# Cross attention on one core: three PSUM banks for each kind of scores instead of four and two, and the small results moved to the projections' bank

**Trace summary.** One profiled execution on the slowest core, in us unless ns is written; L12 is line 12 of the kernel. 1 busy time (PEld: TensorE's weight loads), 2 busy tenths in 40 slices (PEclk: granted clock), 3 DMA queues, 4 the chain that ended last, 5 costly groups with the idle time before them and its releaser, 6 DMA issues. The chain is left out here.

```text
span 2768.2 us, 95705 instructions
## 1 busy us (share of the span) xinstructions
PE 2516.4 (91%) x29950; PEld 2005.2 (72%) x29951; DVE 1814.5 (66%) x5178; ACT 1735.1 (63%) x6375; POOL 1396.5 (50%) x2914
## 2 busy tenths in 40 slices
PE   7999997899999999969888869999999799999995
PEld 6888886566666666648667757888888688888884
DVE  3555565566666666655333447888888488888886
ACT  4666664355555555412555647888888578888883
POOL 2333332233333333336676446777777266666664
PEclk9999999799999999979999989999999899999997
DMA  6323233111111111113232211111111111111100
GB/s 157 99 82 88 81 88 78 39 44 44 44 41 45 40 45 39 31 56 104 71 78 73 66 58 46 52 51 51 51 48 43 33 29 33 33 30 30 31 27 10
DMA packets 270160, 151.37 MB, mean 55 GB/s; under 512 B 51776, under 2 KB 263744, under 8 KB 270016
## 3 DMA queue, kind: packets, MB, share of 16 engines
q1 hardware_dynamic: 261312, 131.57, 17.8%
q0 software_dynamic: 8704, 17.97, 1.8%
HBM read 92.52 MB, written 48.51 MB: 51 GB/s over the span
## 5 line engine op out<-in xcount | busy, mean ns | idle before, releaser
L1576 ACT ACTIVATE pr<-psT 120x512 f32<-120x512 f32 (+1 forms) x512 | 277.9, 595 | 302.7 <-PE psT L1483 302.7
L1186 ACT ACTIVATE pr<-psS,small 128x128 f32<-128x128 f32 x1024 | 365.9, 383 | 96.0 <-DVE small L1257 93.4
L1621 DVE TENSOR_REDUCE small<-psS 128x4 f32<-128x992 f32 x256 | 303.5, 1186 | 93.4 <-PE psS L1487 93.4
L1473 PE MATMUL psT<-cross_Qm,cross_xf 32*120 32x512 f32 (+1 forms) x1024 | 307.4, 643 | 48.0 <-DVE cross_xoT L1669 43.5
L1186 ACT ACTIVATION_READ_ACCUMULATOR pr<-psS,small 128x1 f32 x1024 | 226.2, 221 | 0.0
L2163 POOL DMA_INDIRECT results<-experts_ob,experts_xb x144 | 138.5, 962 | 116.3 <-ACT experts_ob L1983 103.2
L1257 DVE TENSOR_REDUCE small<-psS 128x8 f32<-128x1024 f32 x128 | 156.8, 1225 | 61.6 <-PE psS L1151 61.6
L1478 PE MATMUL psS<-cross_xf,cross_Qm 32*128 32x248 f32 x1024 | 194.0, 430 | 0.9 <-DVE small L1621 0.9
L2103 DVE SCALAR_TENSOR_TENSOR experts_bgh<-experts_bth,psS 128x256 f32<-128x256 f32 x144 | 60.7, 421 | 199.1 <-ACT experts_bth L1975 199.1
L955 POOL TENSOR_SCALAR pr<-pr,small 128x120 f32<-128x120 f32 x512 | 179.1, 366 | 23.9 <-DVE small L909 23.9
L813 ACT ACTIVATE pr<-psS,small 128x120 f32<-128x120 f32 x512 | 178.6, 389 | 5.4 <-DVE small L928 5.4
(11 more groups left out here) (318 smaller groups left out, 7763.4 us busy)
## 6 DMA issues: line engine op xcount, KB each, us to landing
self_parts<-results SPq DMA_DIRECT2D x64, 192.0 KB, 2.4
slots<-blank SPq DMA_DIRECT2D x18, 520.0 KB, 4.7
experts_xb<-slots SPq DMA_DIRECT2D x144, 65.0 KB, 1.9
self_near<-in_x SPq DMA_DIRECT2D x128, 64.0 KB, 1.9
between<-self_xo SPq DMA_DIRECT2D x128, 64.0 KB, 1.6
cross_x<-between SPq DMA_DIRECT2D x128, 64.0 KB, 1.8
cross_res<-between SPq DMA_DIRECT2D x128, 64.0 KB, 1.8
self_x<-in_x SPq DMA_DIRECT2D x64, 64.0 KB, 1.8
```

Source lines behind the costliest of these rows:

```text
L1186: last = act.activation(pr[e.slot % 4][:, cols], K.S[e.slot % 2][:, cols], ACT.Exp, bias=nmax[e.slot % 4][:, n:n + 1], accum_out=tot[k.slo ...
L1473: pe.matmul(T[0:size, 512 * n:512 * n + 512], xf[t.slot][rows(g), every][:, places[ck]], Qm[t.slot][rows(g), :], start=True, stop=False)
L1576: act.activation(PT[k][0:sizes[ck], half], T[0:sizes[ck], half], ACT.Exp).then_inc(exped, 1)
L1621: dve.tensor_reduce(out, src, AX.X, ALU.max, negate=True).then_inc(maxed, 1)
```

**Starting point.**

- time, median of 3 runs (lowest to highest): 2766.59 us (2761.22 to 2768.04)
- the profiled execution: its time, its span: 2770.02 us, 2768.2 us
- first and last start of a T matmul of this stage (line 1473): 505.1 us, 1185.2 us
- TensorE busy, share of the span: 91%
- in 600 to 1100 us, granted clock: 1.00 in each 100 us
- in 600 to 700 us, busy: PE, DVE, ACT, POOL: 90.19, 68.27, 51.79, 36.03 us

**Computes.**

```python
# x1: 64 sequences, 128 queries; x2: fside, 128 keys; memory_k = memory_v = ctx, 120 keys
H, D = 16, 8
q = (x1 @ Wq + bq).reshape(Bn, Nq, H, D).transpose(0, 2, 1, 3)
k = concatenate([x2 @ Wk + bk, memory_k], axis=1)      # 248 keys
v = concatenate([x2 @ Wv + bv, memory_v], axis=1)
attn = softmax(einsum('bhqd,bhkd->bhqk', q, k) * D ** -0.5, axis=-1)
out = einsum('bhqk,bhkd->bhqd', attn, v).reshape(Bn, Nq, 128) @ Wp + bp
x = layernorm(x + out)
```

**Modification.** The four S banks become one tensor. In this stage three of them hold S and the fourth goes to T, which then has three banks as well. The eight halves of a step take the banks by `turn`, 0 1 2 0 1 2 0 1, for both kinds. `before` names the half that had the bank last, and `seen` how many of the step's maxima instructions must be done before that half's bank is free. The maxima stay one instruction for a round where its two banks adjoin; round 1 has banks 2 and 0 and takes two, so a step has five. NB, the logits and xoT now go to W0 in place of S[0]: NB is made ahead of round 1 instead of behind it, and the others between rounds 1 and 2 as before. On VectorE, the scaling of the weighted sums goes ahead of the bias of v, and the copies of logits and xoT go behind the maxima of round 1.

```diff
-    K.S = [K.ctx.enter_context(K.nc.psum_tensor(f"psS{i}", [P, 1024], F32)) for i in range(2)]
+    K.SS = K.ctx.enter_context(K.nc.psum_tensor("psS", [P, 2048], F32))
+    K.S = [K.SS[:, 0:1024], K.SS[:, 1024:2048]]
     K.T = K.ctx.enter_context(K.nc.psum_tensor("psT", [P, 1024], F32))
...
     places = (slice(0, CTX), slice(CTX, CTX + P))
-    S, T = K.S, K.T
+    S = [K.SS[:, 512 * i:512 * i + 512] for i in range(3)]
+    T = [K.T[:, 0:512], K.T[:, 512:1024], K.SS[:, 1536:2048]]
+    turn = (0, 1, 2, 0, 1, 2, 0, 1)
+    before = (6, 7, 5, 0, 1, 2, 3, 4)
+    seen, most = (1, 1, 2, 3, 4, 4, 5, 5), 5
     W0, W1 = K.W[2], K.W[3]
...
                     size = sizes[ck]
-                    if t.live:
-                        need(pe, nb_sb, t.done())
-                    if c.live:
-                        if r == 0:
-                            need(pe, masked, c.done())
-                            need(pe, qk_sb, c.done(2))
-                        need(pe, maxed, c.done(R, r - 1) if r >= 2 else (c - 1).done(R, r + 3))
-                        if r == 2:
-                            need(pe, nb_sb, (c - 1).done())
-                            need(pe, turned_sb, (c - 5).done())
+                    if c.live and r == 0:
+                        need(pe, masked, c.done())
+                        need(pe, qk_sb, c.done(2))
                     for n in range(2):
-                        g = tg[n]
+                        h = 2 * r + n
+                        g, to = tg[n], T[turn[h]]
                         if t.live:
-                            need(pe, exped, t.done(2 * R, 2 * k - 1 + n) if k else (t - 1).done(2 * R, 2 * R - 1 + n))
-                            pe.matmul(T[0:size, 512 * n:512 * n + 512],
-                                      xf[t.slot][rows(g), every][:, places[ck]], Qm[t.slot][rows(g), :],
+                            h0 = before[h]
+                            of, k0, _, _, _, _ = round_of(c if h0 < h else c - 1, h0 // 2)
+                            need(pe, exped, of.done(2 * R, 2 * k0 + h0 % 2 + 1))
+                            pe.matmul(to[0:size, :], xf[t.slot][rows(g), every][:, places[ck]], Qm[t.slot][rows(g), :],
                                       start=True, stop=False)
-                        g = sg[n]
+                        g, to = sg[n], S[turn[h]]
                         if c.live:
-                            pe.matmul(S[r % 2][:, 512 * n:512 * n + CTX + P], Qm[c.slot][rows(g), P * j0:P * j0 + P],
+                            need(pe, maxed, (c if before[h] < h else c - 1).done(most, seen[before[h]]))
+                            pe.matmul(to[:, 0:CTX + P], Qm[c.slot][rows(g), P * j0:P * j0 + P],
                                       xf[c.slot][rows(g), every], start=True, stop=True)
                     for n in range(2):
-                        g = tg[n]
+                        h = 2 * r + n
+                        g, to = tg[n], T[turn[h]]
                         if t.live:
-                            pe.matmul(T[0:size, 512 * n:512 * n + 512], onesb[rows(g), 0:size], NB[t.slot % 2][rows(g), :],
+                            need(pe, nb_sb, t.done())
+                            pe.matmul(to[0:size, :], onesb[rows(g), 0:size], NB[t.slot % 2][rows(g), :],
                                       start=False, stop=True).then_inc(T_ps, 1)
-                        g = sg[n]
+                        g, to = sg[n], S[turn[h]]
                         if c.live:
-                            pe.matmul(S[r % 2][:, 512 * n + 256:512 * n + 256 + CTX + P],
-                                      Qm[c.slot][rows(g), P * j0 + P:P * j0 + 2 * P],
+                            pe.matmul(to[:, 256:256 + CTX + P], Qm[c.slot][rows(g), P * j0 + P:P * j0 + 2 * P],
                                       xf[c.slot][rows(g), every], start=True, stop=True).then_inc(S_ps, 1)
...
                 def step(c):
-                    a, m, n, o = c + 2, c - 1, c - 3, c - 2
+                    a, b, m, n, o, w = c + 2, c + 1, c - 1, c - 3, c - 2, c - 4
+                    z, v = c - 5, c - 6
                     scores(c, 0)
                     weigh(c - 2, 0)
-                    scores(c, 1)
-                    z, v = c - 5, c - 6
-                    if z.live:
-                        need(pe, normed, z.done())
-                        need(pe, turned_sb, v.done())
-                    if m.live or z.live:
-                        need(pe, maxed, c.done(R, 1) if c.live else nseq * R)
+                    if b.live:
+                        need(pe, qk_sb, b.done(2))
+                        need(pe, v_sb, b.done())
+                    if w.live:
+                        need(pe, summed, w.done())
                     if m.live:
...
                         for j in range(J):
-                            last = pe.matmul(S[0][:, P * j:P * j + P], diag[m.slot % 2][:, P * j:P * j + P], K.identb[:],
+                            last = pe.matmul(W0[:, P * j:P * j + P], diag[m.slot % 2][:, P * j:P * j + P], K.identb[:],
                                              start=True, stop=True)
                         last.then_inc(nb_ps, 1)
-                    if not z.live and v.live:
+                    scores(c, 1)
+                    if m.live:
+                        need(pe, nb_sb, m.done())
+                    if a.live:
+                        need(pe, x_in[a.slot], a.p * 32 + 32)
+                        pe.transpose(W0[:, 0:P], x[a.slot][:], K.ident[:]).then_inc(in_ps, 1)
+                    if z.live:
+                        need(pe, normed, z.done())
+                    if z.live or v.live:
                         need(pe, turned_sb, v.done())
                     if v.live:
-                        last = pe.matmul(S[0][:, 640:640 + EXPERTS], xoT[v.slot][:], K.gate[:], start=True, stop=True)
+                        last = pe.matmul(W0[:, 256:256 + EXPERTS], xoT[v.slot][:], K.gate[:], start=True, stop=True)
                     if z.live:
-                        last = pe.transpose(S[0][:, 512:640], xo[z.slot][:], K.ident[:])
+                        last = pe.transpose(W0[:, P:2 * P], xo[z.slot][:], K.ident[:])
                     if z.live or v.live:
                         last.then_inc(turned_ps, 1)
-                    if a.live:
-                        need(pe, x_in[a.slot], a.p * 32 + 32)
-                        need(pe, qk_sb, (a - 1).done(2))
-                        need(pe, v_sb, (a - 1).done())
-                    if a.live or n.live:
-                        need(pe, summed, (c - 4).done())
-                    if a.live:
-                        pe.transpose(W0[:, 0:P], x[a.slot][:], K.ident[:]).then_inc(in_ps, 1)
                     if n.live:
...
                         need(pe, oT_sb, n.done())
+                    if z.live:
+                        need(pe, turned_sb, z.done())
                     if a.live:
...
                         for n in range(2):
-                            half = slice(512 * n, 512 * n + 512)
                             need(act, T_ps, t.done(2 * R, 2 * k + 1 + n))
-                            act.activation(PT[k][0:sizes[ck], half], T[0:sizes[ck], half], ACT.Exp).then_inc(exped, 1)
+                            act.activation(PT[k][0:sizes[ck], 512 * n:512 * n + 512], T[turn[2 * r + n]][0:sizes[ck], :],
+                                           ACT.Exp).then_inc(exped, 1)
...
                             need(act, oT_ps, n.done())
+                        if (c - 5).live or (c - 6).live:
+                            need(act, turned_ps, (c - 5).done())
                         act.copy(xf[a.slot][:, 0:P], W0[:, 0:P]).then_inc(in_sb, 1)
...
                     if c.live:
-                        need(dve, S_ps, c.done(2 * R, 2 * r + 2))
                         need(dve, split, (c - 2).done(5))
-                        out = nmax[c.slot % 2][:].rearrange("p (g j) -> p g j", g=G)[:, sg[0]:sg[0] + 2, j0:j0 + 2]
-                        src = S[r % 2][:].rearrange("p (g j k) -> p g j k", g=2, j=2)[:, :, :, 0:CTX + P]
-                        dve.tensor_reduce(out, src, AX.X, ALU.max, negate=True).then_inc(maxed, 1)
+                        for n in ((0,), (1,)) if r == 1 else ((0, 1),):
+                            need(dve, S_ps, c.done(2 * R, 2 * r + n[-1] + 1))
+                            out = nmax[c.slot % 2][:].rearrange("p (g j) -> p g j", g=G)[
+                                :, sg[n[0]]:sg[n[-1]] + 1, j0:j0 + 2]
+                            at = 512 * turn[2 * r + n[0]]
+                            src = K.SS[:, at:at + 512 * len(n)].rearrange("p (g j k) -> p g j k", j=2, k=256)[:, :, :, 0:CTX + P]
+                            dve.tensor_reduce(out, src, AX.X, ALU.max, negate=True).then_inc(maxed, 1)
...
                         dve.reciprocal(r[:, :, 3], second[:, :, HD]).then_inc(inverted, 1)
-                    if b.live:
-                        need(dve, proj_ps, b.done())
```

(22 more changed lines are left out.)

**Outcome.** New time over old: 0.9841, so faster.

| | before | after |
|---|---|---|
| median (lowest to highest) | 2763.9 us (2759.33 to 2768.04), 4 runs | 2720.36 us (2716.5 to 2722.35), 4 runs |
| ratio, 95% interval | | 0.9841, 0.982 to 0.9863 |
| span of the profiled execution | 2768.2 us | 2714.7 us |
| one step, mean over 600 to 1100 us | 414.36 us / 39 steps = 10.62 us | 410.09 us / 42 steps = 9.76 us |
| from the first to the last start of a T matmul | 505.1 to 1185.2 us, 680.1 us | 507.8 to 1135.5 us, 627.7 us |

(A step is measured from one transpose of the weighted sums to the same transpose of a later step.) The kernel is 43.5 us faster, 38 to 50 us by the interval. Both the start of the stage and what follows it are as they were; the stage alone is 52.4 us shorter.

The account below looks back on a forecast made before the run. TensorE was taken to set the pace: 1.0 us of idle time gone from each step, less 0.3 to 0.4 us of new waits, saves 0.65 us, times 64 sequences 42 us, so 2725 us, 2704 to 2750 us in 8 of 10 cases.

Parts of the forecast that it names:

- The sum: Per step, 1.0 us of idle time gone, 0.3 to 0.4 us of new waits, 0.65 us saved; times 64 sequences 42 us.
- The change takes both waits away.: TensorE's idle 0.75 us ahead of round 2 and about 0.28 us ahead of the first weighted sum both go.
- Round 2 can follow the transposes at once.: With the small results out of the scores bank, round 2 loses its 0.75 us wait for VectorE's output copy.
- The shorter lead of the maxima costs 0.3 to 0.4 us of a step.: Round 3's second S half waits some 0.3 us for round 2's maxima, next round 0 some 0.1 us for round 3's.
- Round 1 is spared: Round 1 should not wait for maxima, since making NB ahead of it lets those of round 0 end.
- The way to the other side: Every round's second S half waits about 0.4 us for late maxima, 1.6 us a step: 2805 us; chance of slower 0.06.

**Why the prediction was right, and which of its steps missed.**

The forecast was 2725 us, 2704 to 2750 us; measured were 2720.36 us, against 2763.9 us before. The direction and the main cause were right. The sum came out near for a saving of a step that was in truth larger: 0.86 us of a step (10.62 to 9.76 us), where it had 0.65 us.

(A step has four rounds of scores. In each, the T halves are the scores that ScalarE's exponentials read, and the S halves those whose maxima VectorE takes. The small results are the transposed maxima, "NB", the gate's logits and the transposed output.)

The main cause of the gain: TensorE no longer waits for small results that stand in a scores bank. Before, it sat idle 0.72 us of every step ahead of round 2 until VectorE had copied the transposed output out (34.0 us in 47 steps). With the small results in the projections' bank and the new order on VectorE, but with the old banks, the kernel took 2731.38 us, against 2753.15 us with the new order alone and 2765.11 us for the kernel before. The banks in threes bring the rest, down to 2720.36 us. By steps, taken one after the other in this sequence: 10.62, 10.48, 9.97 and 9.76 us, so 0.15 us for the order, 0.51 us for the small results and all that moved with them on TensorE, 0.20 us for the banks. What NB alone, or the transposed output alone, would give was not tried apart.

Where the time of a step went, in us, as means over 600 to 1100 us of each trace:

| part of a step | before | new order alone | small results moved too, old banks | changed kernel | changed kernel, shorter maxima |
|---|---|---|---|---|---|
| round 0, to the first weighted sum | 1.63 | 1.28 | 1.28 | 1.44 | 1.28 |
| round 1 | 1.28 | 1.49 | 1.28 | 1.28 | 1.28 |
| NB, transposes and waits, outside the rounds | 1.68 | 1.68 | 1.08 | 0.99 | 0.98 |
| round 2 | 1.37 | 1.38 | 1.73 | 1.34 | 1.35 |
| round 3 | 1.38 | 1.37 | 1.31 | 1.42 | 1.28 |

The weighted sums and the projections took 3.28 us in all of them. The third row fell by 0.69 us from before to the changed kernel, most of the 0.86 us. Why round 2 takes 1.34 to 1.38 us also where its exponentials are done early (in the kernel before they had ended at 901.54, and it started at 902.07) stays open.

**"The change takes both waits away."** Held: TensorE's idle time in the stage went from 64.25 to 0.17 us. That the scaling ahead of the bias of v matters for itself held too: put back alone in the changed kernel it cost 15 us, with 1.63 us from the start of round 0 to the weighted sums in place of 1.44 us.

**"Round 2 can follow the transposes at once."** Right in the changed kernel, but for a reason that the prediction did not have; this is the step that missed. It counted only waits for maxima as the price of the new banks and gave the third T bank no value. With two T banks round 2 can not run at once: its second T half waits for the exponentials of round 1, and the round takes 1.75 us in place of 1.35 us. The kernel before had such a wait too, hidden in time that counts as busy. TensorE's timeline of its round 3, from the second T half to the end of the round, and ScalarE's exponentials of its round 2:

```profile
904.57 0.69 PE L1473 MATMUL psT<-cross_Qm,cross_xf 32*120 32x512 f32 x1
...
905.83 0.33 PE L1550 MATMUL psW<-ident,cross_OT 128*128 128x128 f32 x1
```

```profile
903.43 1.09 ACT L1576 ACTIVATE pr<-psT 120x512 f32<-120x512 f32 x2 [1.73 <-PE psT L1483]
```

The exponentials end at 904.52, the half starts at 904.57, and the round takes 905.83 - 904.45 = 1.38 us against 1.28 us for a round that waits for nothing. With the new order alone, round 0 and the wait behind it became 0.35 us shorter, and 0.21 us of that turned up as a wait of round 1 for the exponentials (1.49 us in place of 1.28 us).

**"The shorter lead of the maxima costs 0.3 to 0.4 us of a step."** Held in size and in both places. The second S half of round 3 started 0.31 us late, when the maxima of round 2 had ended, and round 0 started its halves 0.09 to 0.18 us late; the two rounds took 0.14 and 0.16 us longer than 1.28 us. With maxima of 0.68 us in place of 1.19 us the same kernel took 2700.5 us, 20 us less, 0.31 us of a step. That this is the lead and not VectorE's load is shown by the same shortening with four S banks: the step stayed at 9.97 us. "Round 1 is spared" held as well, with 1.28 us (881.63 to 882.91). What the prediction had wrong is the base that it added this cost to: round 3 had taken 1.38 us before, waiting for exponentials, so by the table it became only 0.04 us longer. That makes 0.10 us of the 0.21 us that the sum fell short; the rest is in smaller differences, as round 0 with the wait behind it was 0.35 us longer than 1.28 us where the prediction counted 0.28 us.

**The way to the other side**, in which every round's second S half waits for 0.4 us, did not come about. In round 1 it was close: the maxima of round 0 ended at 881.63, and the second S half started at 881.68. It was 0.31 us late in round 3, 0.19 us in round 0 and 0.21 us in round 2, but no round became longer than 1.28 us by more than 0.16 us.

**The sum.** It had 42 us; the step gives 64 times 0.86 us = 55 us, the stage in the trace is 52.4 us shorter, and the medians differ by 43.5 us. What is left between the last two was not settled. It is within what varies outside the stage: in the seven traces the span without the stage, whose code no kernel changed there, ran from 2078.1 to 2094.5 us. So the predicted time is closer to the measured one than the sum behind it deserved, and that is luck.

**What to carry to other kernels.**

- When one wait of the bounding engine goes, look up which buffer it will ask for next and when that becomes free: with the old banks the freed round 2 started at 888.30, the exponentials that its second T half needed ended at 888.74, and moving the small results paid in full only together with a third bank for T.
- Banks for a rotation are worth what the reader behind them is late. Moving one from S to T cost 0.31 us of waiting for maxima and took away more of waiting for exponentials, net 0.20 us of a step; with the maxima shortened, so that nothing waited for them, the same move was worth 0.52 us. Which share is best follows from when each reader ends.
- Results that need few columns can share a bank that has an idle stretch, and should not hold up one that the bounding engine rotates through.

**What the runs showed of the hardware.**

By the profile's record of busy time, a busy TensorE hid waits. In 600 to 1100 us it was busy for 500.00 us in the changed kernel, 499.77 us with shorter maxima and 499.15 us with the old banks, while their steps were 9.76, 9.45 and 9.97 us. What told them apart was the length of one round, 1.28 us where nothing waits, and the starts of its four matmuls. The Trainium skill, page "Perfetto Trace Analysis", section "Identifying the Most-Contended Engine", says that the busy time of matmuls is no good measure of how close TensorE is to its limit, because matmuls are pipelined, and names two others, one of them the time of all weight loads added up, over the window. The first half agrees with these numbers. For the second, take care which number is read. The windows of the changed kernel and of the one with shorter maxima show 360.27 and 342.82 us for the weight loads, less in the faster kernel, though it has more loads in the window (7331 against 7119):

```profile
600.00:1100.00 500.00, 500.00 (x7116) 360.27 (x7119) 395.08 (x975) 281.86 (x616) 193.93 (x563) 1.00 0.16 46
```

```profile
600.00:1100.00 500.00, 499.77 (x7335) 342.82 (x7331) 306.32 (x1004) 289.61 (x631) 199.60 (x580) 1.00 0.17 47
```

That column is the time with at least one load in work. Added up load by load, from their counts and mean durations, it is about 1011 us in the changed kernel and 1042 us with shorter maxima. So the sum that the page names puts the faster kernel ahead, as it should; but it is more than twice the 500 us of the window, since loads overlap here, so it can not be read as a share of it.

A matmul that was late on one row group made a round longer by less than its own delay when it was the last of the four to start: 0.31 us for the second S half of round 3 made the round 0.14 us longer. In round 0, where the second of the four was late by 0.09 us and the two behind it by 0.18 and 0.19 us, the round became 0.16 us longer. That the T matmuls of the other groups, which had started by then, cover the delay in round 3 fits these numbers and was not tested by itself.
